# Expert attention by routing slot instead of by expert, with whole-unit exponentials

**Profile.** How to read it: one execution, slowest core, us unless ns; L and a number is a source line. 1 busy time by engine, 2 the same in 40 slices (tenths; PEclk the granted TensorE clock), 3 DMA queues, 4 the chain that set the end, 5 groups by cost and what they waited for, 6 DMA issues and landing times. The chain is left out here.

```text
span 1173.7 us, 30389 instructions
## 1 busy us (share of the span) xinstructions
PE 1028.9 (88%) x12369; PEld 776.1 (66%) x12369; DVE 719.7 (61%) x1421; ACT 572.7 (49%) x1152; POOL 455.1 (39%) x518
## 2 busy tenths in 40 slices
PE   5899999998687779999999999997899787837994
PEld 4788888887465657777777666664366556525873
DVE  3455555555275478888888888884589487301324
ACT  2455555554253246666676656664455364402120
POOL 1232233232253425544444654422244483370143
PEclk9999999999898779999999999998999798767997
DMA  8300060000000100000000000003952100111235
GB/s 252 131 1 1 1 182 1 1 1 1 1 1 1 37 1 3 3 3 3 3 3 2 3 3 2 2 2 122 377 150 73 38 4 2 51 56 32 57 110 166
DMA packets 42104, 55.26 MB, mean 47 GB/s; under 512 B 3088, under 2 KB 33424, under 8 KB 41584
## 3 DMA queue, kind: packets, MB, share of 16 engines
q1 hardware_dynamic: 39984, 49.07, 13.6%
q0 software_dynamic: 1984, 4.26, 1.1%
HBM read 30.13 MB, written 23.19 MB: 45 GB/s over the span
## 5 line engine op out<-in xcount | busy, mean ns | idle before, releaser
L1583 ACT COPY e_PT<-probsT 128x512 f32<-128x512 f32 x192 | 103.7, 588 | 123.2 <-PE probsT L1431 123.2
L1592 ACT ACTIVATE e_P<-e_P 128x512 f32<-128x512 f32 x192 | 111.3, 633 | 5.0 <-DVE e_P L1689 4.0
L1431 PE MATMUL probsT<-W,e_P 128*128 128x128 f32 x768 | 105.3, 280 | 9.1 <-ACT e_P L1592 9.1
L539 POOL TENSOR_TENSOR c_P<-c_P,c_rl 128x1024 f32<-128x1024 f32 x32 | 60.7, 1897 | 127.9 <-DVE c_rl L679 127.9
L1686 DVE TENSOR_REDUCE e_mx<-scores 128x16 f32<-128x1024 f32 x64 | 78.3, 1224 | 25.1 <-PE scores L1419 23.8
L1431 PEld LDWEIGHTS probsT<-W,e_P 128*128 128x128 f32 x768 | 84.2, 142 | 14.2 <-ACT e_P L1592 11.3
L676 DVE TENSOR_REDUCE c_rl<-c_P 128x8 f32<-128x1024 f32 x32 | 39.0, 1220 | 81.9 <-ACT c_P L363 81.9
L576 PEld LDWEIGHTS misc<-c_xs,c_AQ 128*128 128x128 f32 x488 | 62.3, 194 | 35.0 <-issue 33.5
L1249 POOL TENSOR_TENSOR e_RK<-e_Ks,W 128x512 f32<-128x512 f32 x64 | 66.1, 1042 | 46.3 <-PE scores L1419 26.9
L1689 DVE TENSOR_TENSOR e_P<-scores,e_mx 128x1024 f32<-128x1024 f32 x64 | 78.4, 1225 | 6.9 <-DVE e_mx L1686 0.5
L1444 PEld LDWEIGHTS mixed<-e_Vbd,e_PT 128*64 128x64 f32 x2048 | 64.9, 138 | 25.6 <-issue 19.3
(11 more groups left out here) (373 smaller groups left out, 2341.6 us busy)
## 6 DMA issues: line engine op xcount, KB each, us to landing
hbm_dist<-u_Z SPq DMA_DIRECT2D x16, 768.0 KB, 9.0
u_S<-hbm_dist SPq DMA_DIRECT2D x64, 128.0 KB, 2.9
hbm_results<-c_blank SPq DMA_DIRECT2D x1, 3072.0 KB, 14.5
e_w<-in_w SPq DMA_DIRECT2D x12, 256.0 KB, 2.6
e_dT<-hbm_results SPq DMA_DIRECT2D x12, 256.0 KB, 3.9
W<-in_wpack SPq DMA_DIRECT2D x1, 2489.0 KB, 12.8
hbm_slots<-c_blank SPq DMA_DIRECT2D x6, 350.0 KB, 6.3
e_xin<-hbm_slots SPq DMA_DIRECT2D x6, 350.0 KB
```

The lines of the kernel that those rows point to most:

```text
L539: pool.tensor_tensor(pr, pr, bc(rl[:, a.up, :].unsqueeze(2), [P, PAIRS, KEYS]), ALU.mult).then_inc(s["scaled"], 1)
L1431: last = pe.transpose(K.psT[:, i * P:(i + 1) * P], Pr[:, n % 2, i * P:(i + 1) * P], K.ident)
L1583: act.copy(PT[:, n % 2, half * 512:(half + 1) * 512], K.psT[:, half * 512:(half + 1) * 512]).then_inc(s["tcopied"], 1)
L1592: act.activation(Pr[:, n % 2, cols], Pr[:, n % 2, cols], ACT.Exp, scale=0.5 if n < TOTAL else CSCALE).then_inc(s["exped"], 1)
```

**Old kernel.**

| | us |
|---|---|
| median of 3 timed runs | 1146.18 |
| lowest and highest | 1145.13, 1148.81 |
| span of the profiled execution | 1173.7 |
| its granted clock, mean | 0.937 |
| expert loop, first scores to first cross-attention scores | 419.27 to 669.21 |

**Reference program.**

```python
probs = jax.nn.softmax(x @ router_w + router_b, axis=-1)      # 4 experts
_, top2 = jax.lax.top_k(probs, 2)
for e in range(e_total):
    member = (top2 == e).any(-1)
    w_tok = jnp.where(member, probs[..., e], 0.0)
    ...
    q = (xg @ wq[e] + bq[e]).reshape(b, s, h, hd)              # k and v alike; h = 16, hd = 8
    att = jnp.einsum('bqhd,bkhd->bhqk', q, k) * sm_scale
    att = jnp.where(validg[:, None, None, :], att, -1000000000.0)
    att = jax.nn.softmax(att, axis=-1)
    y = jnp.einsum('bhqk,bkhd->bqhd', att, v).reshape(b, s, d)
    y = y @ wo[e] + bo[e]
    out = out.at[bidx, order].add(wg[..., None] * y)
```

**Patch.** A unit is now a tile and a routing slot: slot 0 holds for each token its first expert, slot 1 its second. There are 32 units. For a slot, the query of each token is kept in its expert's columns and zero in the others'; keys and values of all four experts stand side by side. A score is then a product over four experts x 8 columns in which one expert counts, and a head takes 64 key columns as before. The choice of expert comes as a 0/1 matrix (`selT`), which is also the stationary side of the mask matmuls; `neg` holds the large negative numbers of the tokens outside an expert.

- In the first stage, GpSimd reorders `wq` and `wk` by head (`spread_heads`, `gather_heads`), and SP loads the biases in that order with 32 small transfers (`biasE`).
- In the set-up, `masks` is replaced by `selections`: 48 matmuls spread the turned choices over the experts' rows in six groups, four copied by ScalarE and two by VectorE. Queries and keys of tile 1 are made ahead of the loop too.
- `score` has four mask matmuls of 512 columns and 16 matmuls of 128, on 64 rows x 64 columns of the array, into `psS[0]` alone. `mix` has 66 moving columns instead of 18 and writes `psS[1]`.
- Per tile, GpSimd multiplies the queries by the choices (`select`, two instructions), spreads the keys in one instruction (`keys`) and adds the two slots (`add_slots`) instead of weighing; ScalarE instead of VectorE adds the keys' bias. VectorE multiplies the reciprocal by the router's weight (`fac`) ahead of the product, which now has 512 elements. The values come from four matmuls and need two copies instead of four.
- `exp` is one instruction of 1024 columns in both attentions, and all transposes wait for it.
- The order in a round changes as the diff shows; `out(14)`, the sum of tile 14 and the last mixing move into the cross attention's first rounds, and three of its row tiles are turned at once instead of two.

```diff
+                for i, name in enumerate(("bq", "bk")):
+                    for j in range(4):
+                        for e in range(E0):
+                            sp.dma_start(K.biasE[32 * j + 8 * e:32 * j + 8 * e + 8, i, :],
+                                         bass.AP(K.A["wpack"].tensor, 8 * j * WCOLS + OFF[name][0] + e,
+                                                 [[WCOLS, 8], [32 * WCOLS, 4]]),
+                                         allow_slow_non_contiguous=True).then_inc(K.load["biases"], 16)
...
+                def spread_heads(name, n):
+                    wait(pool, s["heads"], n)
+                    every = w(name).rearrange("p (e g j d) -> p g j e d", e=E0, g=4, j=4)
+                    for g in range(4):
+                        last = pool.tensor_copy(byhead[:, g, :, :, :], every[:, g, :, :, :])
...
+                    pool.tensor_copy(w(name), byhead[:, :, :, :, :].rearrange("p g j e d -> p (g j e d)")).then_inc(s["heads"], 1)
...
+            U, TOTAL = TOPK, TILES * TOPK
+            QT, KT = sb("QT", [P, 4, P]), sb("KT", [P, 4, P])
+            Qs, RK = sb("Qs", [P, 2, TOPK, 4, P]), sb("RK", [P, 2, 4, TB, 2, S])
...
+            mixed = lambda n: (K.psS[1] if n < TOTAL - 1 else K.psOM.rearrange("p b c -> p (b c)")).rearrange(
+                "p (h c) -> p h c", c=S)
...
+                        pool.wait_ge(s["qout"], t + 1)
+                        if t == 0:
+                            pool.wait_ge(q["selout"], 1)
+                        wait(pool, s["scored"], U * (t - 1))
+                        for k in range(TOPK):
+                            pool.tensor_tensor(Qs[:, t % 2, k, :, :], QT[:, :, :],
+                                               bc(selT[:, t, k, :].unsqueeze(1), [P, 4, P]), ALU.mult).then_inc(s["qin"], 1)
...
+                        pool.tensor_tensor(RK[:, t % 2, :, :, :, :].rearrange("p g b j k -> p (g b) j k"),
+                                           bc(KT[:, :, :].rearrange("p g (b k) -> p (g b) k", b=TB).unsqueeze(2), [P, 4 * TB, 2, S]),
+                                           bc(pairmask[:, :].unsqueeze(1).unsqueeze(3), [P, 4 * TB, 2, S]), ALU.mult).then_inc(
+                                               s["kin"], 1)
+
...
+                    def add_slots(t):
...
+                        pool.tensor_tensor(o[:, t % 2, 0, :, :], o[:, t % 2, 0, :, :], o[:, t % 2, 1, :, :], ALU.add).then_inc(
+                            s["summed"], 1)
...
+
+                        pe.wait_ge(q["hot"], 1)
+                        pe.wait_ge(q["ident"], 1)
+                        for i, src in enumerate((hot, out2)):
+                            last = pe.matmul(K.psO[:, i * P:(i + 1) * P], src[:, :, :, :].rearrange("p k t e -> p (k t e)"),
+                                             identb[:, :], start=True, stop=True)
...
+                        slots(0, K.psT)
+                        outside(0, K.psS[0])
+                        slots(1, K.psS[1])
+                        pe.wait_ge(q["selout"], 1)
+                        slots(2, K.psT)
+                        pe.wait_ge(q["selout2"], 1)
+                        slots(3, K.psS[1])
+                        pe.wait_ge(q["selout"], 3)
+                        outside(2, K.psT)
...
+                        for b in range(TB):
+                            for j in range(2):
+                                last = pe.matmul(K.psO[64 * j:64 * j + 64, 256 * b:256 * b + 256].rearrange(
+                                                     "p (m e d) -> p e m d", m=PAIRS, e=E0),
+                                                 xs(t)[:, 64 * b:64 * b + 64], wv[:, j, :, :, :], start=True, stop=True)
...
                     def score(n):
 
                         if n >= TOTAL:
                             return
-                        t, e = divmod(n, U)
+                        t, k = divmod(n, U)
                         wait(pe, s["shifted"], n)
-                        pe.wait_ge(s["qout"], t + 1)
-                        pe.wait_ge(s["kbd"], n + 1)
-                        tiles = [(r, b, slice(32 * r, 32 * r + 32), slice(64 * b, 64 * b + 64)) for b in range(TB) for r in range(4)]
-                        bank = lambda r, cols: K.ps4[cols, r, 0:256]
-                        for r, b, rows, cols in tiles:
-                            pe.matmul(bank(r, cols).rearrange("p (h k) -> p h k", h=4), pick[rows, n % 32, :],
-                                      bc(neg[rows, n // 32, b, :].unsqueeze(1), [32, 4, S]), start=True, stop=False,
-                                      skip_group_check=True)
-                        for r, b, rows, cols in tiles:
-                            last = pe.matmul(bank(r, cols), QT[rows, t % 2, e, cols],
-                                             RK[rows, n % 2, b, :, :].rearrange("p h k -> p (h k)"), start=False, stop=True,
-                                             skip_group_check=True)
+                        pe.wait_ge(s["qin"], n + 1)
+                        half = lambda g: slice(64 * g, 64 * g + 64)
+                        bank = lambda g, b: K.psS[0][half(b), 512 * g:512 * g + 512]
+                        for b in range(TB):
+                            for g in range(2):
+                                pe.matmul(bank(g, b).rearrange("p (h k) -> p h k", h=8), selT[half(g), t, k, half(b)],
+                                          bc(neg[half(g), t, half(b)].unsqueeze(1), [64, 8, S]), start=True, stop=False,
+                                          skip_group_check=True)
+                        pe.wait_ge(s["kin"], t + 1)
+                        for h in range(4):
+                            for b in range(TB):
+                                for g in range(2):
+                                    last = pe.matmul(bank(g, b)[:, 128 * h:128 * h + 128], Qs[half(g), t % 2, k, h, half(b)],
+                                                     RK[half(g), t % 2, h, b, :, :].rearrange("p j k -> p (j k)"), start=False,
+                                                     stop=True, skip_group_check=True)
                         last.then_inc(s["scored"], 1)
...
-                            pe.wait_ge(s["exped"], 2 * n + half + 1)
+                            pe.wait_ge(s["exped"], n + 1)
...
                         for i in range(PAIRS):
+                            g, pair = i // 4, 2 * (i % 4) + i // 4
                             for b in range(TB):
-                                last = pe.matmul(K.psO[64 * b:64 * b + 64, i * 18:(i + 1) * 18],
+                                last = pe.matmul(mixed(n)[64 * b:64 * b + 64, 2 * pair:2 * pair + 2, 0:E0 * HD + 1],
                                                  PT[:, n % 2, i * P + 64 * b:i * P + 64 * b + 64],
-                                                 Vbd[:, t % 2, u, i, b, :, :], start=True, stop=True)
+                                                 Vbd[:, t % 2, b, pair, :, :], start=True, stop=True)
                         last.then_inc(s["mixed"], 1)
...
                     for n in range(TOTAL):
                         t, u = divmod(n, U)
+                        if n == 0:
+                            pe.wait_ge(q["selout"], 4)
+                            pe.wait_ge(q["selout2"], 2)
                         score(n + 1) if n + 1 < TOTAL else wide_score(0)
-                        mix(n - 1)
-                        turn(n)
                         if u == 0:
-                            queries(t + 1)
-                        if u == 1:
-                            keys(t + 1)
-                        if u == 2:
+                            queries(t + 2)
+                            out(t - 2)
+                            mix(n - 1)
+                            turn(n)
+                        else:
+                            keys(t + 2)
+                            mix(n - 1)
+                            oturn(t - 1)
+                            turn(n)
                             values(t + 1)
-                        if u == 3:
-                            oturn(t - 1)
                         if n == TOTAL - 3:
...
+                        if n == 1:
+                            pe.wait_ge(s["normed"], TOTAL - 1)
+                            pe.wait_ge(s["xsum"], TILES - 2)
...
-                        for half in range(2):
-                            cols = slice(half * 512, (half + 1) * 512)
-                            act.activation(Pr[:, n % 2, cols], Pr[:, n % 2, cols], ACT.Exp, scale=0.5 if n < TOTAL else CSCALE).then_inc(s["exped"], 1)
+                        act.activation(Pr[:, n % 2, :], Pr[:, n % 2, :], ACT.Exp, scale=0.5 if n < TOTAL else CSCALE).then_inc(
+                            s["exped"], 1)
...
+                        for g in range(4):
+                            last = act.activation(KT[:, g, :], M[:, g * P:(g + 1) * P], ACT.Identity, bias=K.biasE[:, 1, g:g + 1])
+                        last.then_inc(s["kout"], 1)
...
```

(31 more changed lines are left out.)

350 lines of the change are left out of this document (213 added, 137 removed).

**Outcome.** New time over old: 0.9473, so faster.

The changed kernel takes 1087.54 us (median of four timed runs, 1084.20 to 1089.13) against 1147.49 us (1145.13 to 1149.93) for the one before: ratio 0.9473, 95% interval 0.9446 to 0.9500. The forecast was 1082.0 us in a range of 1062 to 1106, a gain of 64 us; the gain measured is 60.0 us.

What follows compares the result with a forecast made beforehand. TensorE was taken to bound the expert loop. Gain 75.3 us from first scores on, less entry 7.5 and exit 3.5, gave 64 us, taken unscaled off the timed median 1146.2: 1082 us, range 1062 to 1106.

Steps and rivals of the forecast that it cites:

- The bound and its rhythm: Expert loop: TensorE bounds; 10.9 us of its work a tile plus 0.3 of waiting, 5.6 us a unit (5.3 to 6.2).
- no slack: Odd unit: TensorE reaches `keys` at 6.5 us, just when VectorE gives `qout`; 0.3 us a tile added for waiting.
- Scores: Expert loop, per unit: masks and products on 64-row array tiles take 1.33 us against 0.68, between 1.2 and 1.7.
- Mixing: Expert loop, per unit: 66 moving columns instead of 18 are almost free, 1.08 us from start to start; upper end 1.9.
- The blocked factor: VectorE's factor, two SBUF operands, waits for GpSimd's instruction; in even units up to 1.7 us, with 1.55 spare.
- Rival (c): Expert loop: VectorE becomes the bound by blocked factors and the `qout` wait; 1098 to 1114 us, chance 0.13.
- VectorE and GpSimd beside it: Expert loop, per tile of 10.9 us: VectorE busy 8.8, GpSimd 7.9, ScalarE at most 8.7.
- The single exponential: Both attentions: one instruction costs 1.07 us against 1.26; first transpose starts some 0.45 us later, hidden by other TensorE work.
- the uncovered case: Single exponential without TensorE work to hide the later first transpose: 0.45 x 64 = 29 us.
- The entry: Set-up before the loop: longer chain at 0.53 clock puts first scores near 427, 7.5 us later (4 to 12).
- The tail and the exit: Loop's end 2.5 us shorter, nothing left to project; start of cross-attention 3.5 us longer (2 to 6).
- rival (d): Better than forecast: entry 4, scores 1.2, no waits (10.6 a tile), exit 2; 20 us less, 1062 us, chance 0.11.

Runs made afterwards that it cites:

- the two traces of one clock: Changed kernel with an extra VectorE reduction in odd rounds (1090.99 us), and changed kernel with queries of tile 1 written elsewhere (1079.91 us).

**Why the prediction was right, point by point.**

**The bound and its rhythm: right, by terms that make up for each other.** Forecast 10.9 us of TensorE's work and 0.3 of waiting a tile, 11.2; measured 11.16, almost no waiting. The sum of the pieces was 0.27 too low: the scores came 0.12 a unit cheaper (1.21 against 1.33), and the pieces that I took over at 0.93 from the old loop last 0.97 to 1.09 in the new one (transposes +0.14 a tile, queries, keys and `wo` together 3.07 against 2.79, values +0.07, output transposes +0.02). The added wait of 0.3 was not there: "no slack" ahead of `keys` was in truth 0.3 us of slack: TensorE arrives 6.51 us after the odd unit's scores, as forecast, but VectorE is through after 6.23 instead of 6.5. The two errors are of one size and cancel; that the rhythm came out within 0.04 us is luck, that TensorE sets it is not. Around it the loop's sum has two more such errors: the first two units took 9.7 instead of 9.1 us and the last tiles saved 0.9 instead of 2.5, while the two units behind the first two took 9.8 instead of a tile's 11.2.

**Scores: 1.33 forecast, 1.21 measured**, at the lower end named. The 32 products run 1.04 us busy, 0.97 until the next row starts (1.02 taken), and four masks of 512 columns take 0.24 until the first product starts, as taken; the 0.07 for the wait between the two groups does not appear, and no gap is left for a weight load.

**Mixing: 1.08 forecast, 1.08 measured**, and the run with 18 columns gives 1.05. The two rows from which it was taken carried over. The Trainium skill ("TensorEngine Tiling (Array Packing)", Instruction Overhead) has a matmul of one column last as long as one of 60; the 3% between 18 and 66 columns agree with that.

**The blocked factor: right.** 0.23 us in the odd unit and 1.74 to 1.75 in the even one, there beside GpSimd's `keys` (513.13 to 515.02 in the timeline above; the factor ends at 515.10), as argued from the earlier trace rows. Forecast was 1.7 with 1.55 to spare; without the factor VectorE idles 1.78 us more and nothing gets faster. By the Trainium skill ("SBUF — State Buffer", Who interferes with whom) the two would lock each other out for a whole instruction; the trace agrees. Rival (c) built on this and did not come; what stood near it is the odd round, 0.3 us away.

**VectorE and GpSimd beside it: right in sign, low in size.** VectorE was forecast at 8.8 us a tile and is at 129.49 / 150 x 11.16 = 9.6, of which 1.5 are the blocked factor. GpSimd's instructions were taken at 1.04 us as in the earlier trace rows. Its groups in 450 to 600 (busy us, mean ns of one):

```profile
L1287 POOL TENSOR_TENSOR e_Qs<-e_QT,e_selT 128x512 f32<-128x512 f32 x26 | 30.3, 1187 | 0.0
...
L1306 POOL TENSOR_TENSOR e_o<-e_o 128x512 f32<-128x512 f32 x13 | 16.6, 1279 | 36.4 <-DVE e_o L1918 36.4
```

The selections take 1.19 and the sum of the slots 1.28; together 0.5 us a tile more, covered by GpSimd's 27% of idle time (8.2 us a tile in all, 7.9 forecast). Why these two are dearer than the same shape in `keys` before was not tried. ScalarE was put at 8.7 us a tile at most and is at 90.38 / 150 x 11.16 = 6.7; the keys' four pieces took 1.14 together in the loop and not up to 2.4.

**The single exponential: right.** Nothing in the new loop, nothing in the cross attention. The 29 us named for the uncovered case would not have come in the old loop either: there one unit in four is uncovered, at 0.34 us.

**The entry: the step that failed.** Forecast 7.5 (4 to 12), measured 11.1. The chain was priced on TensorE and ScalarE, and two of its terms were wrong in opposite directions. The spreading matmuls were taken at 0.1 us each; eight start within 0.3 to 0.4 us (421.55, then sixteen more from 421.93), so all six groups would be through TensorE in some 2.3 us. What was left out is the wait of the queries of tile 1 for `qin`. The prediction named the new waits inside the loop and asked what is queued behind them, but did not do so for the same line run once ahead of the loop. There the queue behind it holds the copies that TensorE waits for. Removing it brought the entry to 30.83, 4.1 us above that of before, with 3.4 us of full clock that the entry of before, at the lower level from 393.5 on, did not have. With the 4.3 us of the two traces of one clock, an estimate for the entry without this wait at the lower clock is 37.85 - 4.3 = 33.6, 6.9 above before and close to the forecast's 7.5. So the term that failed is this wait, put at nothing.

**The tail and the exit.** The last tiles were to be 2.5 us shorter, since nothing is left to project. They were 0.9 shorter: the last two spacings are 5.51 and 4.32 instead of 5.86 and 5.30, but the one before them is 5.72 instead of 5.30. The changed kernel's timeline of VectorE, GpSimd and TensorE there:

```profile
592.65 1.89 POOL L1296 TENSOR_TENSOR e_RK<-e_KT,e_pairmask 128x1024 f32<-128x1024 f32 x1
592.71 3.72 DVE L1855 TENSOR_SCALAR x_xn<-X,x_mv,x_rstd 128x128 f32<-128x128 f32 x3 [0.28 <-POOL x_rstd L1331]
...
594.50 1.04 POOL L1314 TENSOR_TENSOR e_wb<-e_boe,e_wtok 128x512 f32<-128x512 f32 x1
...
596.35 1.21 DVE L1825 TENSOR_REDUCE e_mx<-scores 128x16 f32<-128x1024 f32 x1
...
598.94 0.41 PE L1517 MATMUL scores<-e_neg,e_selT 64*64 64x512 bf16 x4 [1.24 <-DVE e_P L1828]
```

Three normalisations for the cross attention stand in VectorE's queue beside long GpSimd instructions and take 3.72 us (over the whole stage the mean of this line is 0.52, its median 0.34), and the maximum behind them is late. In the run with `wo` for one expert the same place costs 2.1 us. The exit cost 3.1 us (forecast 3.5). The second cross scores came 5.43 us after the first, not 6.1; the next 6.18 us later, with the clock at its lower level from 616.2 for 3.4 us. In the runs in which the clock stayed up (VectorE longer, without the factor, queries of tile 1 apart) the exit lasted 9.8 to 10.1 us, so 1.5 of the 3.1 are the clock's. That size was right by luck of the clock.

**The first stage: right.** 231.29 us of TensorE there against 231.28.

**The sum.** 75.0 - 11.1 - 3.1 = 60.8, against 75.3 - 7.5 - 3.5 = 64.3: 3.6 of the 4 us between forecast and result are the entry's. The terms of rival (d) don't add up to its 20 us: 3.5 from the entry, 1.5 from the exit and 0.6 for each of 15 or 16 tiles make 14 to 15, so the range's lower end would have been some 1068 and not 1062; the result lies inside either. What stays open is the last part of the entry: how much of it is the clock's in a mean over executions, since each trace shows one.

**What to carry to other kernels.**

Where matmuls are bound by their number and not by their columns, as the mixing here (1.05 us with 18 columns, 1.08 with 66), fold a choice (here the expert) into zeros of the operands: half as many units paid for four times the columns. Price a new wait wherever its line is run, ahead of the loop too, and list what stands behind it in that engine's queue; a single buffer that costs nothing in the loop cost over 4 us at its start. One instruction instead of two halves is free only where other work covers the consumer's wait for the first half.

**What the runs showed of the hardware.**

A VectorE product of 64 elements with both operands in SBUF took 0.23 us alone and 1.75 us beside a GpSimd instruction of 1.89 us; three 128-column normalisations took 3.72 us beside GpSimd instructions, the longest 1.91, where their median is 0.34. TensorE's granted clock in an entry of 38 us fell and rose differently in executions of the same instructions: 37.5 us at the lower level in seven traces, whose entries agree to 0.03 us, and 13.7 and 17.1 in another with 3.4 at the full level between them. That alone moved the entry by 2.8 us, and a drop of 3.4 us at the exit was worth 1.5. And the unchanged last stage took some 32 us longer in one execution, in which TensorE's transposes came late for no reason that the profile shows; the other traces don't have this.
